# A transformer block with routed experts: routing casts and copies dropped, scatters issued earlier, table zeros in three pieces

**Trace summary.** The page is one execution under the profiler, slowest core; times in us unless marked ns, Lnnn a source line. Parts: engine busy times, 40 slices in busy tenths (PEclk is TensorE's granted clock), DMA queues, the critical chain, the costliest instruction groups (busy, mean ns, idle before and its releaser), DMA issues.

```text
span 1211.8 us, 31762 instructions
## 1 busy us (share of the span) xinstructions
PE 1060.7 (88%) x8745; PEld 929.6 (77%) x8746; DVE 884.1 (73%) x2367; ACT 572.7 (47%) x1346; POOL 611.5 (50%) x957
## 2 busy tenths in 40 slices
PE   0799888888888888559999999999999999999996
PEld 0576656566656665449989999899999999999995
DVE  2488999989898988856555555555555568989886
ACT  1687666667676665213333333333333334333332
POOL 2356777777777777642222222222222206666665
PEclk9899999999999999669999999999999999999998
DMA  7022121212121221212222222222222225555554
GB/s 226 27 69 81 60 72 59 69 62 74 58 68 58 81 70 48 80 45 68 66 68 68 68 64 68 68 65 68 67 65 68 68 77 154 163 163 164 162 158 121
DMA packets 108755, 103.31 MB, mean 85 GB/s; under 512 B 34849, under 2 KB 97378, under 8 KB 108130
## 3 DMA queue, kind: packets, MB, share of 16 engines
q1 hardware_dynamic: 91346, 65.91, 18.2%
q0 software_dynamic: 16768, 31.48, 9.4%
q10 hardware_dynamic: 592, 5.31, 1.3%
HBM read 61.94 MB, written 40.70 MB: 85 GB/s over the span
## 4 chain that ended last, share of the span: by engine, by line
PE 42%; issue 8%; POOL 6%; POOLq 1%; DMA 0%; DVE 0%; ACT 0%; DVEq 0%
PE bank L1084 24%; PE bank L1253 11%; POOL vx L602 5%; PE bank L1264 4%; PE bank L1231 3%; POOL tile_places L599 1%; DMA vx<-xn_rows,tile_ids 0%; POOL table L543 0%; DMA vx<-y_rows,tile_places 0%; POOLq L599 0%; POOLq L91 0%; POOLq L105 0%; POOLq L112 0%; POOLq L80 0%; DVE vx L945 0%
## 5 line engine op out<-in xcount | busy, mean ns | idle before, releaser
L586 POOL DMA_INDIRECT vx<-xn_rows,tile_ids x133 | 125.7, 945 | 325.1 <-DMA tile_ids<-table 195.0
L1062 ACT ACTIVATE oh<-bank 128x384 fp32r<-128x384 f32 x200 | 98.3, 491 | 322.8 <-PE bank L1264 322.8
L987 ACT ACTIVATE vx<-vs,piece 128x384 f32<-128x384 f32 x320 | 174.6, 604 | 71.8 <-PE bank L1127 71.7
L940 DVE TENSOR_TENSOR vx<-vx,bank 128x384 f32<-128x384 f32 x200 | 110.7, 553 | 126.3 <-ACT vx L1071 112.2
L1253 PE MATMUL bank<-wd,oh 128*128 (+1 forms) x600 | 176.7, 349 | 5.5 <-DVE ol L920 5.5
L1084 PE MATMUL bank<-wa_h,xh 128*128 (+1 forms) x400 | 153.6, 384 | 22.3 <-issue 22.3
L543 POOL DMA_INDIRECT table<-ids,place x128 | 128.4, 1003 | 87.3 <-DVE place L821 55.7
L602 POOL DMA_INDIRECT vx<-y_rows,tile_places x128 | 123.3, 964 | 67.5 <-POOL tile_places L599 46.0
L1071 ACT ACTIVATE vx<-bank 128x384 f32<-128x384 f32 x200 | 98.4, 492 | 97.1 <-PE bank L1084 91.5
L920 DVE TENSOR_TENSOR ol<-bank,oh 128x384 fp32r<-128x384 f32 x200 | 111.4, 557 | 40.3 <-ACT oh L1062 38.6
L952 DVE TENSOR_REDUCE vx<-bank 128x192 f32<-128x384 f32 x200 | 111.3, 557 | 39.6 <-PE bank L1253 39.6
(11 more groups left out here) (186 smaller groups left out, 2378.3 us busy)
## 6 DMA issues: line engine op xcount, KB each, us to landing
y_rows<-vx SPq DMA_DIRECT2D x136, 96.0 KB
xn_rows<-xn SPq DMA_DIRECT2D x32, 256.0 KB, 2.0
vx<-xn_rows SPq DMA_DIRECT2D x64, 128.0 KB
xin<-in_x_dram SPq DMA_DIRECT2D x32, 192.0 KB, 2.5
res_rows<-res SPq DMA_DIRECT2D x32, 192.0 KB
xin<-res_rows SPq DMA_DIRECT2D x64, 96.0 KB
out_dram<-vx SPq DMA_DIRECT2D x64, 96.0 KB
table<-kvbd ACTq DMA_DIRECT2D x1, 5184.0 KB, 23.0
```

Source lines behind the costliest of these rows:

```text
L586: pool.indirect_dma_start(xg[:, slot, :], None, xn2_rows, bass.IndirectOffsetOnAxis(ap=tile_ids[:, slot:slot + 1], axis=0)).then_inc(xg_in ...
L987: ins = act.activation(vx[:, :, i, :], vs[:, :, :], ACT.Copy, scale=piece[:, i:i + 1])
```

**Starting point.**

| what | value |
|---|---|
| median of 3 runs | 1214.9 us |
| the profiled execution, its own time | 1213.67 us |
| its span in the trace | 1211.8 us |
| granted TensorE clock, mean | 0.965 |
| busy: TensorE, VectorE, ScalarE, GpSimd | 1060.7, 884.1, 572.7, 611.5 us |
| stage A in the trace | to about 500 us |
| stage B in the trace | from about 530 us |

**Computes.**

```python
x = x + attention(ln(x))          # relu(q), relu(k); kv summed per piece, mixed by a 16 x 16 matrix, 12 heads
t = x.reshape(32, 256, 192)
xf = ln(t).reshape(-1, 192)       # 8192 tokens
logits = xf @ W_router + expert_bias
top_vals, top_idx = jax.lax.top_k(logits, 2)
rw = jax.nn.softmax(top_vals, axis=-1)
shared = (silu(xf @ Wg_s) * (xf @ Wu_s)) @ Wd_s
routed = sum over the two experts e of a token of rw_e * (silu(xf @ Wg[e]) * (xf @ Wu[e])) @ Wd[e]
out = t + shared + routed
```

**Patch.** The routing no longer copies the expert numbers to float (top_f): one_hot compares the unsigned numbers themselves. The places are summed straight into places by VectorE, in the same step as the ranks, and not by way of place_f in the next step; GpSimd makes its own unsigned copy, place, just before it scatters. The zeros come from the tile xn2 in 128 rows, 24 runs of 432 elements in three transfers on SyncE's queue in steps 0 to 2, where one transfer on ScalarE's queue took 96 rows, 6 runs of 2304 elements out of kvbd. The wait for them stands in VectorE's normalise2 instead of own_heads.

```diff
-ZERO_RUN = 6
+ZERO_RUN, ZERO_PARTS = 24, 3
...
-        zero_run = TABLE * ENTRY // (HALF * ZERO_RUN)
-        zero_u = kvbd[:, :, :, :].rearrange("p h i c -> p (h i c)")[:, 0:zero_run].bitcast(U32)
+        zero_run = TABLE * ENTRY // (P * ZERO_RUN)
+        zero_u = xn2[:, :, :].rearrange("p j c -> p (j c)")[:, 0:zero_run].bitcast(U32)
...
 (SyncE, step_a, after load_expert_part(s, 1))
+                if s.number() is not None and 0 <= s.number() < ZERO_PARTS:
+                    if s.number() == 0:
+                        sp.wait_ge(zero_made, 1)
+                    runs = slice(s.number() * ZERO_RUN // ZERO_PARTS, (s.number() + 1) * ZERO_RUN // ZERO_PARTS)
+                    sp.dma_start(table.rearrange("(p n q) o -> p n (q o)", p=P, n=ZERO_RUN)[:, runs, :],
+                                 zero_u.unsqueeze(1).to_broadcast([P, ZERO_RUN // ZERO_PARTS, zero_run])).then_inc(table_zero, 16)
...
 (GpSimd, scatter)
-                    pool.wait_ge(table_zero, 16)
+                    pool.wait_ge(table_zero, 16 * ZERO_PARTS)
...
+                reach_alone(pool, pool_passed, (places_ok, s.n(k + 1)))
+                pool.tensor_copy(place[:, slot, :], places[:, bass.ds(s.linear(U, s.u + k), 1), :].rearrange("p o c -> p (o c)")).then_inc(place_ok, 1)
                 reach_alone(pool, pool_passed, (ids_ok, s.n(k + 1)), (place_ok, s.n(k + 1)))
...
 (VectorE)
             def own_heads(s, k, h):
-                if s.number() == -k:
-                    dve.wait_ge(table_zero, 16)
...
             def normalise2(s, k):
+                if s.number() == -k:
+                    dve.wait_ge(table_zero, 16 * ZERO_PARTS)
...
-            def number_experts(s, k):
-                reach(dve, top_i_ok, s.n(k + 1))
-                reach(dve, hot_ok, s.n(k))
-                dve.tensor_copy(top_f[:, :, :], top_i[:, :, 0:2]).then_inc(top_f_ok, 1)
...
             def one_hot(s, k):
-                reach(dve, top_f_ok, s.n(k + 1))
+                reach(dve, top_i_ok, s.n(k + 1))
...
-                                  top_f[:, :, :].rearrange("p j k -> p (j k)").unsqueeze(2).to_broadcast([P, 2 * J, E]),
+                                  top_i[:, :, 0:2].unsqueeze(3).to_broadcast([P, J, 2, E]),
...
             def sum_places(s, k):
-                dve.tensor_reduce(place_f[:, :], hot_rank[:, :, :, :].rearrange("p j k e -> p (j k) e"), AX.X,
-                                  ALU.add).then_inc(place_f_ok, 1)
+                dve.tensor_reduce(places[:, bass.ds(s.linear(U, s.u + k), 1), :].rearrange("p o c -> p (o c)"), ranks,
+                                  AX.X, ALU.add).then_inc(places_ok, 1)
-
-            def store_places(s, k):
...
-                dve.tensor_copy(place[:, slot, :], place_f[:, :]).then_inc(place_ok, 1)
-                dve.tensor_copy(places[:, bass.ds(s.linear(U, s.u + k), 1), :].rearrange("p o c -> p (o c)"),
-                                place_f[:, :]).then_inc(places_ok, 1)
...
 (VectorE, the list of step_a)
-                for k, stage in ((-3, moments2), (-3, invert2), (-3, normalise2), (-5, store_gap), (-6, store_places_next),
+                for k, stage in ((-3, moments2), (-3, invert2), (-3, normalise2), (-5, store_gap),
...
-                                 (-4, number_experts), (-5, store_places_at_once), (1, split_x_low), (-4, one_hot),
+                                 (1, split_x_low), (-4, one_hot),
...
 (ScalarE)
-            act.wait_ge(zero_made, 1)
-            act.dma_start(table.rearrange("(p n q) o -> p n (q o)", p=HALF, n=ZERO_RUN),
-                          zero_u.unsqueeze(1).to_broadcast([HALF, ZERO_RUN, zero_run])).then_inc(table_zero, 16)
```

More of the change, by code:

```diff
@@ L182, in metaformer @@
         top_i = sb("top_i", [P, J, 8], U32)
-        top_f = sb("top_f", [P, J, 2])
         hot = sb("hot", [P, 2, J, 2, E])
@@ L191, in metaformer @@
         hot_rank = sb("hot_rank", [P, J, 2, E])
-        place_f = sb("place_f", [P, J * 2])
         place = sb("place", [P, 2, J * 2], U32)
@@ L288, in metaformer @@
             sem, ("x2_ps_ok", "x2t_ok", "logit_ps_ok", "logit_ok", "top_ok", "top_i_ok", "gap_ok"))
[L289 to L292, removed]
+        hot_ok, taken_ok, taken_b_ok, sum_ok, so_far_ok = map(
+            sem, ("hot_ok", "taken_ok", "taken_b_ok", "sum_ok", "so_far_ok"))
+        rank_ps_ok, rank_ok, hot_rank_ok, place_ok, places_ok = map(
+            sem, ("rank_ps_ok", "rank_ok", "hot_rank_ok", "place_ok", "places_ok"))
         ids_ok = sem("ids_ok")
@@ L767, in experts @@
             def experts(s, k):
-                reach_alone(dve, dve_passed, (top_ok, s.n(k + 1)), (top_f_ok, s.n(k)))
+                reach_alone(dve, dve_passed, (top_ok, s.n(k + 1)), (hot_ok, s.n(k)))
                 for j in range(J):
@@ L777, in store_gap, with one_hot @@
                 dve.tensor_tensor(gap, top[:, :, 1], top[:, :, 0], ALU.subtract).then_inc(gap_ok, 1)
-            def number_experts(s, k):
+            def one_hot(s, k):
                 reach(dve, top_i_ok, s.n(k + 1))
-                reach(dve, hot_ok, s.n(k))
-                dve.tensor_copy(top_f[:, :, :], top_i[:, :, 0:2]).then_inc(top_f_ok, 1)
-            def one_hot(s, k):
-                reach(dve, top_f_ok, s.n(k + 1))
                 reach(dve, places_ok, s.n(k - 2 + 1))
                 reach(dve, taken_ok, s.n(k - 2 + 1))
-                dve.tensor_tensor(hot[:, s.slot(k, 2), :, :, :].rearrange("p j k e -> p (j k) e"),
-                                  iota_e[:, :].unsqueeze(1).to_broadcast([P, 2 * J, E]),
-                                  top_f[:, :, :].rearrange("p j k -> p (j k)").unsqueeze(2).to_broadcast([P, 2 * J, E]),
+                dve.tensor_tensor(hot[:, s.slot(k, 2), :, :, :],
+                                  iota_e[:, :].unsqueeze(1).unsqueeze(1).to_broadcast([P, J, 2, E]),
+                                  top_i[:, :, 0:2].unsqueeze(3).to_broadcast([P, J, 2, E]),
                                   ALU.is_equal).then_inc(hot_ok, 1)
@@ L803, in own_ranks @@
                 reach(dve, rank_ok, s.n(k + 1))
-                reach(dve, place_f_ok, s.n(k))
+                reach(dve, places_ok, s.n(k))
                 for j in range(J):
@@ L810, in sum_places @@
             def sum_places(s, k):
+                ranks = hot_rank[:, :, :, :].rearrange("p j k e -> p (j k) e")
                 reach(dve, hot_rank_ok, s.n(k + 1))
-                reach(dve, places_ok, s.n(k))
-                dve.tensor_reduce(place_f[:, :], hot_rank[:, :, :, :].rearrange("p j k e -> p (j k) e"), AX.X,
-                                  ALU.add).then_inc(place_f_ok, 1)
-            def store_places(s, k):
-                slot = s.slot(k, 2)
-                reach(dve, place_f_ok, s.n(k + 1))
-                reach(dve, scattered[slot], s.linear(16 * 4 * 2, 16 * 4 * ((s.u + k) // 2)))
-                dve.tensor_copy(place[:, slot, :], place_f[:, :]).then_inc(place_ok, 1)
-                dve.tensor_copy(places[:, bass.ds(s.linear(U, s.u + k), 1), :].rearrange("p o c -> p (o c)"),
-                                place_f[:, :]).then_inc(places_ok, 1)
[L825 to L833, removed]
+                dve.tensor_reduce(places[:, bass.ds(s.linear(U, s.u + k), 1), :].rearrange("p o c -> p (o c)"), ranks,
+                                  AX.X, ALU.add).then_inc(places_ok, 1)
             def step_a(s):
```

**Effect.** New time over old: 0.9757, so faster.

The changed kernel takes 1185.12 us (median of 4 runs, 1182.42 to 1185.25) where the kernel before took 1214.28 us (1212.19 to 1215.3, 4 runs): a ratio of 0.9757, 95% interval 0.9737 to 0.9776, or 29 us less. The profiled execution took 1185.11 us, its span is 1183.2 us (1211.8 us before).

The account below looks back on a forecast made before the run. The prediction took VectorE, held up by a cast waiting for GpSimd, to bound the batches, and TensorE the expert stage. 1214.9 us less 40 for the batches and 7 for the start gave 1168 us, range 1150 to 1190.

Parts of the forecast that it names:

- The cast costs VectorE some 2 us per batch, and its removal gives 1.3 us of that: Routing: the top_f cast waits for GpSimd and delays one_hot and the split; without it 1.3 us less per batch.
- The strongest way to a slower kernel: the lock moves on to normalise2: Routing batches: normalise2 gets blocked instead, batch stays 14.4 us, zeros' wait exceeds start gain; about 1220 us; slower: chance 0.03.
- the lock: Routing batches: a VectorE copy between SBUF tiles waits until GpSimd pauses; the cast took 2.17 us on average.
- The two place copies are short and count little; the earlier scatter frees GpSimd: Routing: dropping VectorE's two place copies counts little; scattering earlier frees GpSimd before the next batch; no size given.
- 13.1 us per batch, 40 us in all: Batches before the expert stage: 13.1 us each instead of 14.4, 1.3 us less over 31 batches, 40 us.
- The start gives 12 us, and the wait for the zeros takes 5 back: Kernel start: ScalarE's first copy near 16 instead of 27.82 us saves 12; batch 0's normalise2 waiting for zeros costs 5.
- the net of 7 us: Kernel start: 12 us saved by later zeros, some 5 us lost waiting for their third piece, net 7 us.
- The expert stage keeps its time: Expert stage, after the batches: bound by TensorE, so its time was to stay unchanged.

**Why the time came out in the range and the reason was wrong.**

The main cause of the 29 us is the earlier scatter. In the kernel before, GpSimd could scatter a batch's token numbers only after VectorE had stored their places in the following step, behind its second normalisation (normalise2); it waited 44.1 us for that in 22 batches, 2.0 us each, and its next work, scaling v for the next batch (scale_v, six instructions), stood behind the four transfers. With the scatter made early alone, the cast and the old zeros kept, the kernel took 1191.0 us, 23.5 us less than the kernel before in the same job, and that wait was gone.

The prediction was 1168 us, 47 us less, within 1150 to 1190. That the 1185 us fell inside was luck: the step on which 40 of the 47 us stood gave 1.9 us, and a step that had no size gave most of the gain.

The prediction's steps, one by one:

- **The cast costs VectorE some 2 us per batch, and its removal gives 1.3 us of that.** This step failed. The cast did take 2.17 us on average, but removing it alone gave 1.9 us in all (1212.69 us), and putting it back into the changed kernel changed nothing (ratio 0.9759 against 0.9757). What stood stuck was whichever of two VectorE instructions came first behind the masking of the kv product (own_heads): the cast, or without it split_x_low, which makes the low part of an operand for TensorE and whose mean went from 739 to 2055 ns. When held for long, both end about when GpSimd's run of scale_v and weight split ends, so the moment at which TensorE gets its split stays nearly the same. VectorE was not the bound by itself: the batch's length was set by a loop through both engines, GpSimd's list with its waits for VectorE.
- **The strongest way to a slower kernel: the lock moves on to normalise2.** The lock did move, but to split_x_low, one instruction further on in the list and ahead of normalise2, which kept its 0.38 us. The batch became shorter all the same, because the loop was shortened elsewhere.
- **The two place copies are short and count little; the earlier scatter frees GpSimd.** The copies are short, 0.16 us each, but GpSimd had to wait for them behind normalise2, and that was the cost. The step left the scatter without a size; it was the largest term.
- **13.1 us per batch, 40 us in all.** From batch 3 to 30 the changed kernel needs 13.35 us per batch (360.38 us in 27), the kernel before 14.35: 1.0 us less, 27 us, of which by estimate some 6 us are TensorE's granted clock: it fell to the lower of its two levels (1.2 of 2.4 GHz) six times between batches 3 and 28 in the kernel before, for 3.4 us each, and not at all there in the changed one. The prediction had no such term. GpSimd has taken on a cast, and then waits 0.8 us per batch for that cast to be done before it may scatter. The step is now GpSimd's list plus the short stretch of split_x_low and one_hot for which GpSimd waits, 0.5 us per batch: with one of six scale_v left out in 20 steps, the kernel took 9.0 us less.
- **The start gives 12 us, and the wait for the zeros takes 5 back.** ScalarE's first copy came 14.1 us earlier, so the 12 us were nearly right. The wait at normalise2 was 6.9 us, and it cost more than itself: TensorE stood idle for 6.16 us, its granted clock fell, to 0.61 and 0.71 in the stretches from 60 to 70 and 70 to 80 us, and the lead went from 7.25 us in batch 0 to 3.5 us in batch 3. With zeros from a tile that nobody needs early, the clock stayed at 1.00, the lead at 14.7 us, and the kernel took 1174.1 us, 11 us less than the changed one. So the net of 7 us was 3.5 us by the lead at batch 3, and 4.6 us between two kernels that differ in the zeros alone (1191.0 and 1186.37 us).
- **The expert stage keeps its time.** It did: its first gather came 28.9 us earlier, the end 28.6 us.

The Trainium skill, on the page "SBUF — State Buffer", section "Who interferes with whom", says that a VectorE instruction with two inputs in SBUF contends with a GpSimd instruction that reads SBUF, that a cast or copy in one of the modes that use both ports contends with GpSimd too, and that the order of issue decides which of them is blocked. The traces agree on the first: split_x_low with both inputs in SBUF went from 0.68 to 2.67 us beside scale_v, while own_heads, with one input in PSUM, kept its 1.75 us beside it. They fit the last as well: with one scale_v moved from GpSimd to ScalarE, split_x_low was unhindered in most batches, and GpSimd's scale_v grew from 610 to 716 ns. The same section of the Trainium skill says that the winner has the shared ports for its whole instruction and the other is blocked meanwhile. In these traces the wait was longer than one instruction: split_x_low was held for 2 us, through several that followed each other, while one scale_v takes 0.56 us from start to start.

**What to carry to other kernels.**

An instruction that looks slow because another engine holds something that it needs is a place where time is spent waiting, not its cause: ask what comes behind it in the list, and whether that would wait for the same thing. Find the loop that closes from batch to batch, here GpSimd's list, the wait for VectorE's place and the scatters ahead of the next scale_v, and cost the change by what it takes out of that loop. A wait that a change adds at the start should be costed with TensorE's clock behind it, not with its length alone.

**What the runs showed of the hardware.**

- A four-element cast on VectorE took 0.15 to 3.7 us, depending on what GpSimd was doing. The hold did not end with one GpSimd instruction: in 13 of the 27 batches between 70 and 470 us of the kernel before it lasted through back-to-back scale_v and the weight split, and the cast ended 0.03 us after that run. In 9 the cast took at most 0.26 us.
- GpSimd waited 0.78 to 0.82 us (0.95 us in the first batch) between its own cast of four elements (0.19 us) and the indirect transfer that reads it.
- While the 5184 KB of zeros were under way at the start, the issue of a small load on SyncE's queue took 2.2 to 2.6 us; without them it took 0.4 to 0.6 us.
